# One TensorE loop in place of 31 written-out attention blocks, and SyncE's transfers in another order

## The chip, the core and the metric

One core of one Trainium2 chip runs the kernel. Its engines are TensorE (PE, with its weight loads PEld), VectorE (DVE), ScalarE (ACT), GpSimd (POOL) and SyncE (SP, which here only issues transfers). The metric is the device time of one launch in microseconds. Three launches of the kernel before took 3831.78, 3839.14 and 3843.75 us, median 3839.14.

## The reference, cut to what matters

A transformer layer in float32: attention whose keys and values are shortened by two, then a feed-forward part. Batch 8, 2048 positions, 256 channels, 16 heads of 16 channels, hidden width 1024.

```python
q = x @ q_w.T + q_b                                   # [8, 2048, 256]
xd = conv(x, stride 2, depthwise, width 3) + conv_b   # [8, 1024, 256]
k, v = xd @ k_w.T + k_b, xd @ v_w.T + v_b
att = softmax(einsum('bhnd,bhmd->bhnm', q, k) / 4)    # 16 heads
out = einsum('bhnm,bhmd->bhnd', att, v)
x = layernorm(x + out @ out_w.T + out_b)
h = layernorm(x) * ln_gamma + ln_beta
y = silu(h @ dequant(fc1) + fc1_bias)
x = layernorm(x + x + 0.5 * (y @ dequant(fc2) + fc2_bias))
```

## The kernel before

The kernel has three stages. `project` (to 256 us) computes q, k and v and writes them to memory in halves whose sum is the float32 value. `attention` (256 to 2955 us) works through 32 blocks of 512 queries; `finish` does the output projection and the feed-forward part of the same 32 blocks.

In `attention` a block has 4 groups of 4 heads (`G`, `HG`), and a group has 8 steps (`KT`), one for each 128 keys; so a block has 32 steps (`STEPS`), and the stage 1024. In each step TensorE issues, by `one_block` at L661 to L684: four score products of this block's queries and keys (`score`, L606), four products with queries on the partitions for a step 13 ahead (`first`, L592, `LEAD`), whose maxima over the keys VectorE takes (L742), and the product of the exponentials with the values (`weigh`, L618, eight float32 products, each of which the hardware runs as two passes). ScalarE takes the exponentials (L708) between the two. When a group's maxima are complete, VectorE turns them into rows (L758), and SyncE copies those rows into row 48 of `q_s` (`load_max`, L517); the first score product of that group waits for them on the semaphore `m_loaded`. A register holds the block number in the loops of VectorE (L784), ScalarE (L722) and SyncE (L557, four blocks each turn). TensorE had no such loop here: its 32 blocks are written out one after the other, and each wait has a constant. In `project` (L223) and in `finish` (L924, four blocks each turn) TensorE does have loops.

SyncE does its work strictly in order. In a block that is not the last of a batch entry, for each group: wait until the group's scores are made, load the next block's q for this group (`load_q`, 6 transfers), wait for the output in `o_sb`, store it (L539), then `load_max` for the group two ahead. In the last block of a batch entry (every fourth, 7 of them have a successor) the keys and values are replaced too: wait until the group's value products are done (`pv_done`), `load_kv` (7 transfers; that of v has 64-byte pieces), store the output, `load_max`, and only then wait for k and v to land, and `load_q`.

Of the kernel before, what the change touches and what calls it, by code (L numbers as in the profile page):

```python
# [29 lines left out]
NB = B * N // QB  # L30
# [5 lines left out]
KT = NK // P  # L36
G = 4
# [5 lines left out]
STEPS = G * KT  # L43
# [85 lines left out]
def load_q(sp, e, n, g):  # L129

    for h in range(2):
        for r, src in enumerate((e["q_hi_d"], e["q_hi_d"], e["q_lo_d"])):
            heads = src[n][g * HG * D:(g + 1) * HG * D, :].rearrange("(a h d) t -> h d a t", h=2, d=D)
            at = h * HALF + r * D
            sp.dma_start(e["q_s"][g][at:at + D, :, :].bitcast(F32), heads[h]).then_inc(e["q_loaded"][g], 16)


def load_kv(sp, e, b, g):

    for h in range(2):  # L140
        for r, src in enumerate((e["k_hi_d"], e["k_lo_d"], e["k_hi_d"])):
            heads = src[b][g * HG * D:(g + 1) * HG * D, :].rearrange("(a h d) t -> h d a t", h=2, d=D)
            at = h * HALF + r * D
            sp.dma_start(e["k_s"][g][at:at + D, :, :].bitcast(F32), heads[h]).then_inc(e["kv_loaded"][g], 16)
    vs = e["v_d"][b][:, g, :].rearrange("p (a d) -> p a d", d=D)
    sp.dma_start(e["v_s"][g][:, :, :, :].rearrange("p t h c -> p (t h) c")[:, :, 0:D], vs).then_inc(e["kv_loaded"][g], 16)


def load_rows(sp, e, n, j):

    sp.dma_start(e["x_res"][j][:, :, :], e["x_blk"][n]).then_inc(e["in_loaded"][j], 16)
    for c in range(CC):
        heads = slice(c * P // D, (c + 1) * P // D)
        sp.dma_start(e["num"][j][:, c, :], e["o_d"][n][heads, 0:D, :]).then_inc(e["in_loaded"][j], 16)


def load_rden(sp, e, n, j):

    for c in range(CC):
        heads = slice(c * P // D, (c + 1) * P // D)  # L160
        each_row = e["rden_d"][n][heads, :].unsqueeze(1).to_broadcast([P // D, D, QB])
        sp.dma_start(e["rden"][j][:, c, :], each_row).then_inc(e["in_loaded"][j], 16)
# [297 lines left out]
def attention(nc, e):  # L460
    o_d, all_dens, all_rdens, ident, q_s, k_s, v_s, q_loaded, kv_loaded = (
        e[k] for k in ("o_d", "all_dens", "all_rdens", "ident", "q_s", "k_s", "v_s", "q_loaded", "kv_loaded"))
# [10 lines left out]
    with ctx:  # L473
# [13 lines left out]
        scored, exped, pv_done, o_up = (sem(n) for n in ("scored", "exped", "pv_done", "o_up"))  # L487
        den_loaded, rden_up, rden_stored = sem("early_den_loaded"), sem("early_rden_up"), sem("early_rden_stored")
        begun = sem("sp_begun2")
        w_up, w_used, b1_mm, b1_up = sem("w_up"), sem("w_used"), sem("b1_mm"), sem("b1_up")  # L490
        QL, KVL, ML, OS = 6 * 16, 7 * 16, 2 * 16, 16
# [16 lines left out]
        @block.sync  # L508
        def _(sp):
            def load_max(n, g):  # L510

                sp.wait_ge(row_up, 1 + G * n + g + 1)
                sp.wait_ge(begun, 1)
                for h in half_rows:
                    at = h * HALF + KROWS
                    row = q_s[g][at:at + 1, :, :].rearrange("p a (t q) -> p (a t) q", t=TT)
                    sp.dma_start(row.bitcast(F32), max_row[g % 2][h * 2 * TT:(h + 1) * 2 * TT, :]).then_inc(m_loaded[g], 16)  # L517

            def one_block(n, refill, next_kv):
                for g in groups:  # L520
                    if refill and next_kv is None:
                        sp.wait_ge(scored, 4 * (STEPS * n + KT * (g + 1)))
                        sp.wait_ge(begun, 1)
                        load_q(sp, e, n + 1, g)
                    elif refill:
                        sp.wait_ge(pv_done, STEPS * n + KT * (g + 1) + 2)
                        sp.wait_ge(begun, 1)
                        load_kv(sp, e, next_kv, g)
                    if not refill and g == G - 2:

                        sp.wait_ge(rden_up, 1)
                        sp.dma_start(all_rdens[0], dens[0][:, :]).then_inc(rden_stored, 16)
                        sp.wait_ge(rden_stored, 16)
                        for i in two:
                            load_rden(sp, e, i, i)
                    sp.wait_ge(o_up, 1 + G * n + g + 1)
                    sp.wait_ge(begun, 1)
                    heads = o_d[n][g * HG:(g + 1) * HG, :, :].rearrange("h c t -> (h c) t")
                    sp.dma_start(heads, o_sb[g % 2][:, :]).then_inc(o_stored[g % 2], 16)  # L539
                    if g + 2 < G:  # L540
                        load_max(n, g + 2)
                    elif refill:
                        load_max(n + 1, g + 2 - G)
                    if refill and next_kv is not None:
                        sp.wait_ge(kv_loaded[g], KVL * (next_kv + 1))
                        sp.wait_ge(begun, 1)
                        load_q(sp, e, n + 1, g)

            sp.sem_inc(begun, 1)
            for given in (*o_stored, *m_loaded, o_up, row_up, ht_mm, hlo_up, r1_up, x1b_up, hid_up):  # L550
                sp.sem_inc(given, 1)
            load_max(0, 0)
            for g in groups[2:]:
                load_kv(sp, e, 0, g)
                load_q(sp, e, 0, g)
            load_max(0, 1)
            with sp.Fori(0, B - 1) as b:  # L557
                for j in range(BPB):
                    one_block(BPB * b + j, True, b + 1 if j == BPB - 1 else None)
            for j in range(BPB - 1):  # L560
                one_block(BPB * (B - 1) + j, True, None)

            for i in two:
                sp.wait_ge(o_stored[i], 1 + OS * (DEN - 1) * P // H * G // 2)
            for k in range(DEN - 1):
                sp.dma_start(dens[k][:, :], all_dens[k]).then_inc(den_loaded, 16)
            for i in two:
                load_rows(sp, e, i, i)
            one_block(NB - 1, False, None)
            sp.wait_ge(rden_up, DEN - 1)  # L570
            for k in range(1, DEN - 1):
                sp.dma_start(all_rdens[k], dens[k][:, :]).then_inc(rden_stored, 16)
            sp.wait_ge(rden_stored, 16 * (DEN - 1))
            for i in two:
                sp.wait_ge(o_stored[i], 1 + OS * NB * G // 2)

        @block.tensor
        def _(pe):
# [18 lines left out]
            def score(n, s, u):  # L597

                n, s = (n + 1, s - STEPS) if s >= STEPS else (n, s)
                g, t, a, h = s // KT, s % KT, u // 2, u % 2  # L600
                if t == 0 and u == 0:
                    pe.wait_ge(m_loaded[g], 1 + ML * (n + 1))
                skipped = SKIP if s == 0 and u < RING - SKIP else 0
                pe.wait_ge(exped, 4 * (STEPS * n + s) + u + 1 + skipped)
                at = slice(h * HALF, h * HALF + KROWS + 1)
                pe.matmul(bank(s, u)[:, :], k_s[g][at, a, t * P:(t + 1) * P],  # L606
                          q_s[g][at, a, :], start=True, stop=True).then_inc(scored, 1)
# [54 lines left out]
            def one_block(n, more):  # L662
                for s in range(STEPS):
                    ahead = more or s + LEAD < STEPS
                    follow = more or s + 1 < STEPS
                    if follow:
                        score(n, s + 1, 1)
                    if ahead:
                        first(n, s + LEAD, 0)
                        first(n, s + LEAD, 1)  # L670
                    else:
                        again(s, 0)
                    if follow:
                        score(n, s + 1, 2)
                    weigh(n, s, 0)
                    if follow:
                        score(n, s + 1, 3)
                    if ahead:
                        first(n, s + LEAD, 2)
                        first(n, s + LEAD, 3)  # L680
                    else:
                        again(s, 1)
                    if more or s + 2 < STEPS:
                        score(n, s + 2, 0)  # L684
                    weigh(n, s, 1)
                    if not more and ROWS_AT <= s < ROWS_AT + TT:
                        first_rows(s - ROWS_AT)
# [4 lines left out]
                    first(0, part, u)  # L692
            for k in range(HG + 1):
                score(0, k // HG, k % HG)
            for n in range(NB):
                one_block(n, n < NB - 1)
            hidden_bias()
            first_hidden()

# [527 lines left out]
```

## Time and profile before

| | |
|---|---|
| median of three launches | 3839.14 us |
| the profiled launch | 3843.75 us, of which the span from first to last instruction is 3841.9 us |
| mean granted TensorE clock | 0.986 of full speed |
| attention stage, 256 to 2955 us | one block takes 82.9 us |
| instruction packets of TensorE's fetch queue (q8) | 206, 3.38 MB |

Busy time of each engine, and the span cut into 40 slices, each digit a tenth:

```profile
PE 3774.7 (98%) x30812; PEld 1940.1 (50%) x30812; DVE 3464.4 (90%) x4528; ACT 2706.0 (70%) x4969; POOL 843.8 (22%) x553
DVE  9868999999999999999999999999996778787875
ACT  4427888888888888888888888888886333434343
PEclk9978999999999999999999999999999999999999
```

A busy TensorE is not one at its peak, since the ends of matmuls are modelled. Instructions that only move registers, branch, wait on a semaphore or start a transfer are not counted as busy; where a row names an engine with a q (SPq, PEldq), it is of that engine's sequencer, which reads the instructions and hands them to the engine.

### The profile page before, as it was taken

How to read it: one execution, taken by the hardware profiler on the slowest of the kernel's cores; microseconds unless marked ns; L12 is line 12 of the kernel's file. 1: busy time of each engine (PE TensorE's matmuls, PEld its weight loads, DVE VectorE, ACT ScalarE, POOL GpSimd, SP SyncE). 2: the span in 40 equal slices, each digit the busy share in tenths (PEclk: the TensorE clock that was granted, in tenths of full speed). 3: DMA queues.
4: the chain of work that ended last, by engine and by line, in shares of the span. 5: the costliest groups of instructions: out<-in, count | busy, mean ns of one | idle time of the engine just before them, and what ended most of it. 6: DMA issues, size and time to landing. Idle time of an engine off the chain costs nothing. (4 is left out here: it accounts for less than half of the span.)

```text
span 3841.9 us, 86895 instructions
## 1 busy us (share of the span) xinstructions
PE 3774.7 (98%) x30812; PEld 1940.1 (50%) x30812; DVE 3464.4 (90%) x4528; ACT 2706.0 (70%) x4969; POOL 843.8 (22%) x553
## 2 busy tenths in 40 slices
PE   9979999999999999999999999999999999999998
PEld 5643333333333333333333333333334899999998
DVE  9868999999999999999999999999996778787875
ACT  4427888888888888888888888888886333434343
POOL 6520300000000000000000000000001878777785
PEclk9978999999999999999999999999999999999999
DMA  8991125014212410510330151133112222222220
GB/s 297 349 209 52 54 41 73 29 36 65 44 36 40 69 36 30 74 40 29 51 63 31 36 74 35 36 51 58 36 40 79 70 75 78 82 71 87 66 87 28
DMA packets 315572, 272.35 MB, mean 71 GB/s; under 512 B 156593, under 2 KB 225201, under 8 KB 315314
## 3 DMA queue, kind: packets, MB, share of 16 engines
q1 hardware_dynamic: 314194, 264.36, 28.0%
q8 instruction: 206, 3.38, 0.4%
q0 software_dynamic: 1120, 4.19, 0.3%
q14 instruction: 52, 0.43, 0.0%
HBM read 157.30 MB, written 110.10 MB: 70 GB/s over the span
## 5 line engine op out<-in xcount | busy, mean ns | idle before, releaser
L742 DVE TENSOR_REDUCE half_max<-first_ps 128x2 f32<-128x1024 f32 x2038 | 2442.2, 1217 | 85.2 <-PE first_ps L592 56.4
L708 ACT ACTIVATE probs<-score_ps 128x512 f32<-128x512 f32 x4096 | 2209.0, 599 | 409.6 <-PE pv_ps L618 302.0
L606 PE MATMUL score_ps<-q_s,k_s 49*128 49x512 f32 x4096 | 1565.7, 452 | 0.3 <-ACT probs L708 0.3
L592 PE MATMUL first_ps<-k_s,q_s 48*128 48x512 f32 x4076 | 1468.8, 454 | 22.5 <-PEq L189 9.5
L618 PE MATMUL pv_ps<-probs,v_s 128*32 128x256 f32 x16384 | 1317.4, 393 | 6.5
L606 PEld LDWEIGHTS score_ps<-q_s,k_s 49*128 49x128 f32 x4096 | 643.8, 185 | 877.8 <-ACT probs L708 820.0
L618 PEld LDWEIGHTS pv_ps<-probs,v_s 128*32 128x32 f32 x16384 | 323.1, 108 | 748.2 <-issue 634.3
L592 PEld LDWEIGHTS first_ps<-k_s,q_s 48*128 48x128 f32 x4076 | 586.1, 187 | 69.4 <-DVE half_max L742 58.5
L857 POOL TENSOR_TENSOR num<-num,rden 128x1024 f32<-128x1024 f32 x2 | 4.7, 2370 | 2500.9 <-DMA rden<-rden_d 2500.9
L1032 ACT ACTIVATE act_f<-fc_ps,b 128x512 f32<-128x512 f32 x256 | 174.7, 683 | 449.7 <-PE fc_ps L985 447.5
L1109 DVE CAST a_hi<-act_f 128x512 fp32r<-128x512 f32 x256 | 268.9, 1051 | 132.6 <-ACT act_f L1032 132.4
L1161 POOL TENSOR_TENSOR a_lo<-act_f,a_hi 128x512 fp32r<-128x512 f32 x256 | 339.0, 1329 | 86.4 <-DVE a_hi L1109 86.4
L998 PE MATMUL fc_ps<-w_hi,a_hi 128*128 128x256 f32 x1024 | 297.3, 290 | 0.9 <-DVE r L1095 0.9
L998 PE MATMUL fc_ps<-w_hi,a_lo 128*128 128x256 f32 x1024 | 289.6, 283 | 0.0
L998 PE MATMUL fc_ps<-w_lo,a_hi 128*128 128x256 f32 x1024 | 289.2, 282 | 0.0
L985 PE MATMUL fc_ps<-h_hi,w_hi 128*128 128x512 f32 x512 | 204.2, 399 | 10.2 <-ACT act_f L1032 5.6
L985 PE MATMUL fc_ps<-h_lo,w_hi 128*128 128x512 f32 x512 | 202.5, 396 | 0.0
L985 PE MATMUL fc_ps<-h_hi,w_lo 128*128 128x512 f32 x512 | 201.8, 394 | 0.0
L998 PEld LDWEIGHTS fc_ps<-w_hi,a_hi 128*128 128x128 f32 x1024 | 195.5, 191 | 8.7 <-POOL a_lo L1161 1.1
L998 PEld LDWEIGHTS fc_ps<-w_lo,a_hi 128*128 128x128 f32 x1024 | 195.6, 191 | 7.8
L998 PEld LDWEIGHTS fc_ps<-w_hi,a_lo 128*128 128x128 f32 x1024 | 195.5, 191 | 0.0
L1157 POOL TENSOR_TENSOR rstd<-var_e,minus_half 128x4 f32<-128x4 f32 x94 | 99.1, 1055 | 133.8 <-DVE var_e L1069 133.7
(108 smaller groups left out, 2558.0 us busy)
## 6 DMA issues: line engine op xcount, KB each, us to landing
q_s<-q_hi_d SPq DMA_DIRECT2D x512, 64.0 KB, 2.1
o_d<-o_sb SPq DMA_DIRECT2D x128, 256.0 KB, 2.1
x_t<-x_c_in SPq DMA_DIRECT2D x32, 512.0 KB, 5.5
q_hi_d<-q_hi SPq DMA_DIRECT2D x32, 512.0 KB, 4.3
q_lo_d<-q_lo SPq DMA_DIRECT2D x32, 512.0 KB, 4.7
k_s<-k_hi_d SPq DMA_DIRECT2D x128, 128.0 KB, 4.2
q_s<-q_lo_d SPq DMA_DIRECT2D x256, 64.0 KB, 2.1
x_res<-x_in SPq DMA_DIRECT2D x32, 512.0 KB
```

The source lines that it names most:

```text
L592: done = pe.matmul(first_ps[keys][:, h, :], q_s[g][at, a, t * P:(t + 1) * P], k_s[g][at, a, keys * 512:(keys + 1) * 512], start=True, stop ...
L606: pe.matmul(bank(s, u)[:, :], k_s[g][at, a, t * P:(t + 1) * P], q_s[g][at, a, :], start=True, stop=True).then_inc(scored, 1)
L618: last = pe.matmul(pv_ps[h * VC:(h + 1) * VC, queries], v_s[g][:, t, h, :], probs[s % 2][:, h, queries], start=t == 0 and part == 0, stop= ...
L708: nc.scalar.activation(probs[s % 2][:, u, :], bank(s, u)[:, :], ACT.Exp).then_inc(exped, 1)
L742: dve.reduce_max(half_max[g % 2][:, :, a * TT + t, keys], first_ps[keys][:, :, :], AX.X)\
L857: pool.tensor_tensor(num[j][:, :, :], num[j][:, :, :], rden[j][:, :, :], ALU.mult).then_inc(attn_up, 1)
L985: last = pe.matmul(fc1_ps[f % 2][:, :], w[:, c, cut], h[:, c, :], start=i == 0, stop=i == len(pairs) - 1)
L998: last = pe.matmul(fc2_ps[t // 2][:, t % 2, :], a[j][:, f, cut], w[:, f, :], start=f == 0 and i == 0, stop=f == FC - 1 and i == 2)
L1032: nc.scalar.activation(act_f[f % RING][:, :], fc1_ps[f % 2][:, :], ACT.Silu, bias=b1[:, f:f + 1]).then_inc(act_up, 1)
L1109: dve.tensor_copy(a_hi[j][:, f, :], act_f[f % RING][:, :]).then_inc(ahi_up, 1)
L1157: pool.tensor_tensor(rstd[k][:, :], var_e[k][:, :], minus_half[:, :], ALU.pow).then_inc(pw[k], 1)
L1161: pool.tensor_tensor(a_lo[j][:, f, :], act_f[f % RING][:, :], a_hi[j][:, f, :].bitcast(F32), ALU.subtract)\
```

## The change

On SyncE, `load_max` for the next group now stands at the head of a group's turn and no longer behind the store of the group before. In blocks without new keys that gives the same order as before. In the last block of a batch entry, `load_q` and the wait for k and v ahead of it now come before the store of the output, and so before the next `load_max`; and the `load_max` that belonged to the end of a loop turn now stands behind the branch. On TensorE, a loop with the block number in a register (`Fori`) replaces 31 of the 32 written-out blocks; only the last stays by itself.

```diff
             def one_block(n, refill, next_kv):
                 for g in groups:
-                    if refill and next_kv is None:
-                        sp.wait_ge(scored, 4 * (STEPS * n + KT * (g + 1)))
+                    if g + 1 < G:
+                        load_max(n, g + 1)
+                    elif refill:
+                        load_max(n + 1, 0)
+
+                    if refill:
+                        if next_kv is None:
+                            sp.wait_ge(scored, 4 * (STEPS * n + KT * (g + 1)))
+                        else:
+                            sp.wait_ge(pv_done, STEPS * n + KT * (g + 1) + 2)
+                            sp.wait_ge(begun, 1)
+                            load_kv(sp, e, next_kv, g)
+                            sp.wait_ge(kv_loaded[g], KVL * (next_kv + 1))
                         sp.wait_ge(begun, 1)
                         load_q(sp, e, n + 1, g)
-                    elif refill:
-                        sp.wait_ge(pv_done, STEPS * n + KT * (g + 1) + 2)
-                        sp.wait_ge(begun, 1)
-                        load_kv(sp, e, next_kv, g)
...
                     sp.dma_start(heads, o_sb[g % 2][:, :]).then_inc(o_stored[g % 2], 16)
-                    if g + 2 < G:
-                        load_max(n, g + 2)
-                    elif refill:
-                        load_max(n + 1, g + 2 - G)
-                    if refill and next_kv is not None:
-                        sp.wait_ge(kv_loaded[g], KVL * (next_kv + 1))
-                        sp.wait_ge(begun, 1)
-                        load_q(sp, e, n + 1, g)
...
-            load_max(0, 1)
...
-            for n in range(NB):
-                one_block(n, n < NB - 1)
+            with pe.Fori(0, NB - 1) as n:
+                one_block(n, True)
+            one_block(NB - 1, False)
```

TensorE's instructions in two steps in the middle of a block; ISA and REGISTER_ALU rows are instructions that compute the value of a wait in a register. Before:

```order
L618 MATMUL pv_ps<-probs,v_s 32x256 x4
L606 MATMUL score_ps<-q_s,k_s 128x512
L592 MATMUL first_ps<-k_s,q_s 128x512 x2
L606 MATMUL score_ps<-q_s,k_s 128x512
L618 MATMUL pv_ps<-probs,v_s 32x256 x4
```

With the change, in the loop:

```order
L602 REGISTER_ALU
L604 MATMUL score_ps<-q_s,k_s 128x512
L588 REGISTER_ALU
L590 MATMUL first_ps<-k_s,q_s 128x512 x2
L602 ISA
L604 MATMUL score_ps<-q_s,k_s 128x512
L616 MATMUL pv_ps<-probs,v_s 32x256 x4
L693 REGISTER_ALU
L693 COMPARE_AND_BRANCH
```

The matmuls stand as they did; three register instructions came between them, and these nine rows are the end of the loop's body, with its branch. In all the body has 512 matrix products, 130 REGISTER_ALU, 71 ISA, 4 semaphore instructions and the branch.

SyncE at the end of the last block of a batch entry, from the transfer of v on. Before:

```order
L146 DMA v_s<-v_d 128x32x16
L539 ISA
L539 DMA o_d<-o_sb 128x512
L512 REGISTER_ALU
L517 DMA q_s<-max_row 1x8x128 x2
L135 ISA
L135 DMA q_s<-q_hi_d 16x2x512 x2
L135 DMA q_s<-q_lo_d 16x2x512
L135 ISA
L135 DMA q_s<-q_hi_d 16x2x512 x2
L135 DMA q_s<-q_lo_d 16x2x512
L557 REGISTER_ALU
```

With the change:

```order
L146 DMA v_s<-v_d 128x32x16
L135 ISA
L135 DMA q_s<-q_hi_d 16x2x512 x2
L135 DMA q_s<-q_lo_d 16x2x512
L135 ISA
L135 DMA q_s<-q_hi_d 16x2x512 x2
L135 DMA q_s<-q_lo_d 16x2x512
L546 ISA
L546 DMA o_d<-o_sb 128x512
L555 REGISTER_ALU
L555 COMPARE_AND_BRANCH
```

The six q transfers moved ahead of the store, and the two `max_row` transfers are gone from here: they are the first of the next turn, behind the branch:

```order
L555 ISA
L517 DMA q_s<-max_row 1x8x128 x2
L528 ISA
L135 ISA
L135 DMA q_s<-q_hi_d 16x2x512 x2
```

Ahead of the change the first rows of a turn were those of the wait for the scores and of the q transfers.

## Rows read from the trace of the kernel before

Columns of a window: start and end, length, busy us (count) of PE, PEld, DVE, ACT and POOL, granted TensorE clock, share of the DMA engines, GB/s.

**Rows 1.** Windows: common block, last block of a batch entry: busy us, clock.
```profile
1041.20:1124.10 82.90, 82.47 (x770) 31.09 (x770) 80.36 (x85) 70.92 (x133) 0.00 (x0) 1.00 0.11 33
875.20:958.20 83.00, 82.61 (x770) 31.06 (x772) 80.44 (x85) 71.00 (x133) 0.00 (x0) 1.00 0.52 67
```

**Rows 2.** Timeline of PE at a block boundary: start, us, line, operation.
```profile
1039.73 0.50 PE L606 MATMUL score_ps<-q_s,k_s 49*128 49x512 f32 x1
...
1040.97 0.50 PE L606 MATMUL score_ps<-q_s,k_s 49*128 49x512 f32 x1
...
1042.33 0.49 PE L606 MATMUL score_ps<-q_s,k_s 49*128 49x512 f32 x1
```

**Rows 3.** The page's group of value products on TensorE, with its count.
```profile
L618 PE MATMUL pv_ps<-probs,v_s 128*32 128x256 f32 x16384 | 1317.4, 393 | 6.5
```

**Rows 4.** Transfers by queue, 400 to 2880 us: packets, MB, share.
```profile
q8 instruction: 180, 2.95, 0.5%
```

**Rows 5.** The same, 3008 to 3108 us: first turn of TensorE's finish loop.
```profile
q8 instruction: 6, 0.10, 0.4%
```

**Rows 6.** The same, 3108 to 3774 us: its other turns; the only queue.
```profile
q1 hardware_dynamic: 38928, 50.86, 22.7%
issues: line engine op xcount, KB each, median us to landing
```

**Rows 7.** The same, 972 to 1304 us: one turn of SyncE's loop.
```profile
q14 instruction: 5, 0.04, 0.0%
```

**Rows 8.** SyncE's loop branch, 970 to 976 us: ns, first and last start.
```profile
L557 SPq COMPARE_BRANCH  x1: 50/50/50, 972.1 to 972.1; - x1
L557 SPq FUSED_REGOPS  x1: 68/68/68, 974.5 to 974.5; - x1
```

**Rows 9.** Transfers by queue, 972 to 976 us: packets, MB, share.
```profile
q14 instruction: 2, 0.02, 1.5%
q8 instruction: 1, 0.02, 1.5%
```

**Rows 10.** TensorE's finish loop branch, and the timeline behind it.
```profile
L924 PEldq COMPARE_BRANCH  x1: 208/208/208, 3444.7 to 3444.7; - x1
...
3446.75 0.39 PE L985 MATMUL fc_ps<-h_hi,w_hi 128*128 128x512 f32 x1
```

**Rows 11.** TensorE's blocking wait at L604, and weight loads behind it.
```profile
L604 PEldq EVENT_SEMAPHORE  x1: 51/51/51, 1037.4 to 1037.4; - x1
...
1037.92 0.16 PEld L618 LDWEIGHTS pv_ps<-probs,v_s 128*32 128x32 f32 x8 [0.24 <-issue]
```

**Rows 12.** Timeline of SyncE in the last block of a batch entry.
```profile
895.96 0.33 SPq L144 DMA_DIRECT2D k_s<-k_hi_d  x1
...
899.39 5.08 SPq L539 DMA_DIRECT2D o_d<-o_sb  x1
905.26 1.38 SPq L517 DMA_DIRECT2D q_s<-max_row  x2
906.99 1.04 SPq L135 DMA_DIRECT2D q_s<-q_hi_d  x2
...
909.55 0.37 SPq L135 DMA_DIRECT2D q_s<-q_lo_d  x1
```

**Rows 13.** Weight load of the score product that needs a group's maxima.
```profile
912.77 0.18 PEld L606 LDWEIGHTS score_ps<-q_s,k_s 49*128 49x128 f32 x1
```

**Rows 14.** Two `max_row` transfers, and the last window in which they moved.
```profile
884.64 1.34 SPq L517 DMA_DIRECT2D q_s<-max_row  x2
...
886.60:886.85 0.25, 0.25 (x8) 0.00 (x0) 0.25 (x2) 0.25 (x1) 0.00 (x0) 1.00 0.07 17
```

**Rows 15.** Windows with TensorE's clock, columns as in rows 1.
```profile
290.00:320.00 30.00, 30.00 (x172) 9.79 (x168) 17.79 (x20) 16.34 (x29) 0.00 (x0) 0.50 0.08 23
330.00:377.00 47.00, 46.82 (x440) 17.60 (x440) 45.48 (x48) 40.16 (x76) 2.04 (x3) 1.00 0.13 37
...
2987.00:2988.60 1.60, 0.00 (x0) 0.00 (x0) 1.31 (x3) 0.74 (x2) 1.60 (x2) 1.00 0.00 0
```

## The prediction, as put on record before the changed kernel ran

> **What bounds the kernel now.** I read the windows first, by stage. In attention a block of 32 steps takes 82.9 us; TensorE is busy 82.5, VectorE 80.4, ScalarE 70.9 of it, and a block in which new keys are loaded takes no longer than a common one (83.0) [rows 1]. TensorE and VectorE are both near full, so the timeline has to say who leads. TensorE's score products that open a half step start at 1039.73 and 1040.97, 1.24 us apart, with something running all the time between; the next comes 1.36 later, since the value product waits there for ScalarE's copy of a group's output [rows 2]. Thus the attention stage runs at TensorE's own pace, and whatever stops TensorE is paid in full. What can stop it: the reading of its instructions, and the semaphores it waits on. The busy shares show neither, so the queues and the branches come next.
>
> **How instructions reach TensorE.** In a step there are 4 score and 4 `first` products of one pass and 8 value products of two: 16384 records over 1024 steps are 16 [rows 3]. That is 24 matmuls and 24 weight loads, 48 instructions, 1536 in a block, and some 12 waits. In 400 to 2880 us, 29.9 blocks, queue q8 fetched 180 packets, 6.02 in a block: a packet of 16.4 KB is a page of 257 instructions (256, since counts of this sort come in powers of two) [rows 4]. Pages are fetched one ahead: as the sequencer enters one page, the next is fetched.
>
> Which loops stay in the buffer is to be read from two loops that exist now. TensorE's finish loop has 1406 instructions (all such counts are of the program, each pass of a product two), 5.5 pages; it touches 6 and reads 1 ahead. Six packets are fetched around its first turn [rows 5], none in the other six turns [rows 6]: the buffer holds at least 7 pages. SyncE's loop has pages of 8.2 KB, 128 instructions, and 460 instructions, which touch 4 pages, and one is read ahead. That loop fetches 5 pages in each turn [rows 7], so its buffer doesn't hold 5, and after the branch it gets nothing until a page is there: branch at 972.1, next instruction at 974.5, a stall of 2.4 us [rows 8].
>
> The new body on TensorE has 512 products (256 of one pass, 256 of two: 1536 instructions), 201 register instructions, 4 waits and a branch: 1742, 6.8 pages. In front of it stand 563 instructions, 2.2 pages, and the body ends at 2305, a little beyond page 9: it touches 8 pages (2 to 9) and reads number 10 ahead, 9 in all. No row shows a buffer of 8 or 9. SyncE's holds at most 4 small pages; twice that number, with large pages, would be 8 here. I take it that 9 don't fit and that each of the 30 backward jumps (31 turns) stalls as SyncE's does.
>
> The Trainium skill (Runtime: NRT & Kernel Launch, Instruction fetch mechanics) gives TensorE 128 KiB, 2048 instructions, in blocks of 16 KiB. By that size as a count of instructions the body of 1742 fits, and the first term below would be nothing; by blocks it is 8, one less than the 9. The same section says that a taken jump stalls if its target is outside a window of two pages; by rows 5 and 6 this trace disagrees, as a loop of six pages jumps back six times without a packet.
>
> **What a jump costs.** Stall: 2.4 us from SyncE's row [rows 8]. TensorE's page is twice as large: between 972 and 976 us, q14's two packets took 1.5% of 16 engines' 4 us, 0.48 us each, q8's one took 0.96 [rows 9]; plus 0.5. The branch itself takes 0.2 [rows 10]. Sum 3.1 us. Against it stands what is queued: TensorE's branch at 3444.7 is followed by the first product from beyond it at 3446.75 (its weight load 0.1 earlier), without a gap, so the sequencer was 1.9 us ahead, 33 instructions as I count them [rows 10]. In attention 33 instructions last 33 x 82.9 / 1548 = 1.8 us; I take 1.7, as a blocking wait stands 3.5 us before the boundary. The gap is 3.1 - 1.7 = 1.4 us; I add 0.1 for the register instruction that opens the body, and give 0.2 back, for part of the two waits behind the boundary (1.36 for 1.24 is one) would be over by then [rows 2]. So 1.3 us, times 30 = 39 us. Bounds: a stall of 2.4 less 1.9 is 0.5, 15 us in all; a cover of only 1.1 gives 2.0, 60 us. The finish loop now touches 7 pages, with its page ahead 8; if 8 don't fit, six jumps cost about 1.2 each, 7 us, in the upper bound only.
>
> The 201 register instructions take 32 to 73 ns; with 37 that is 7.4 us of the sequencer in a block. It has the time: behind the blocking wait that ends at 1037.47, 2 instructions of the score product and 15 of the value product had been handed on when the last of the eight weight loads began at 1037.97, 29 ns each at most [rows 11]. 1536 x 29 ns + 7.4 = 52 of 82.9 us. Cost nothing; the queue in front of the array hides it. If that cover were gone, the 7.4 us would count for each block.
>
> **SyncE.** In common blocks the order of transfers is the same. In the 7 blocks with new keys, count from the first k transfer, K = 895.96. The q transfers start when k and v have landed, at 906.99, K + 11.0, and end at 909.92, K + 14.0 [rows 12]; over the 28 groups the start is K + 10.8 to 12.9, with a median of 11.2. Before, the store and `max_row` stood ahead of that wait, `max_row` at K + 9.3. Now: q until K + 14.1, the store (0.4, no longer 5.1, since v's small pieces no longer fill the queue), some 0.5 of registers and waits, and `max_row` at K + 15.0. It lands 2.1 us after the first of its two begins: begun at 884.64, last moved in 886.60 to 886.85 [rows 14]. So K + 17.1. TensorE needs it at 912.77, K + 16.8 [rows 13]. Late by 0.3 in the median, by up to 2 where v is late, and by nothing in the third group, whose need is 0.5 later: on average some 0.35 over 22 groups, 8 us. The fourth is another matter: its `max_row` stands behind SyncE's branch, whose 2.5 us [rows 8] make it 3 us late; six times 3.0 = 18 us. What waits then is TensorE's sequencer; behind it stand the value product, and by it ScalarE and VectorE. Sum 26 us. Bounds: landing 0.7 sooner and only the six at 2.0, 12 us; six at 4 and the others at 1, 46 us. The later store costs nothing, its buffer is next written two groups, 41 us, on; the earlier q is needed 3 steps into the second next group and gains nothing.
>
> **Sum.** 39 + 26 = 65 us. The profiled launch took 3843.75, span 3841.9; it was the slowest of the three, and its time plus 65 is 3909. Counted from the median, 3839 + 65 = 3904 us. I predict 3904; by the bounds of both terms (27 to 113) this case reaches from 3866 to 3952.
>
> **Rivals.**
> - The body stays in the buffer, and only SyncE's part is paid: 3839 + 26 = 3865 us. For it: fewer than 2048 instructions, and no packet in the finish loop's turns. Against: 9 pages, and SyncE's loop with one page too many refetches all of them.
> - No change, the other side: the buffer holds 9 pages, and `max_row` lands in time, as SyncE has room for it in its queue and its pages return more quickly than in the trace. One mechanism: both are waits with a deadline, 1.8 us of queued work and K + 16.8. It decides if landing plus order stay below them: 3839 us. Against it, the branch's 2.5 us alone make the fourth group late.
> - The clock falls. At 290 to 320 us the clock stood at 1.2 GHz with TensorE busy all the time in this same mix, 172 matmuls in 30 us; at 2.4 GHz there are 440 in 47 [rows 15]. So the level, once lost, comes back slowly here: those 30 us hold work for 18, a loss of 12 us a fall. If each of the six 3 us gaps brings one, +70: 3975 us; if all 30 jumps do, +350: above 4250. For it: the mix is slow to win the clock back. Against: a gap of 1.6 us (2987 to 2988.6) left it at 2.4 GHz [rows 15].
> - The sequencer binds, as its queue can't be filled with register instructions between: 31 x 7.4 = 229 us, 4069 us. Against: the 29 ns.
>
> **Chances.** Forecast 0.62; buffer holds 0.12; clock falls 0.12; no change 0.08; sequencer binds 0.03; a gain that I don't see, for instance from fewer instruction packets, 0.03. Range 3850 to 3980: it leaves out no change, any gain, the bound sequencer and the worst of the clock. The forecast's own range is 3866 to 3952. A difference under 0.3% (12 us) can't be told from none: faster 0.03, same 0.09, slower 0.88.
>
> **What would show it.** Page step: in attention q8 must fetch packets through all blocks (some 9 a block if a jump empties the buffer); a count near 10 for the whole stage means that the loop fits. Jump: a gap of about 1.4 us on TensorE every 84 us, behind L693's branch. SyncE: TensorE idle some 3 us before a score product, six times, 17 us after the end of a block with new keys, at a wait in L602. Registers: the 1.24 us half step must stay. Wrong would be a block time of 82.9, a longer half step, or a clock of 0.5 inside attention.

## The result: 10% slower, by a clock that falls at every jump

The changed kernel takes 4238.78 us in the median of four launches, 4221.61 to 4267.73; the kernel before, run beside it, took 3836.93. The ratio is 1.105, with a 95% interval of 1.099 to 1.112. The prediction of 3904 us had the sign and missed the size by 335 us, far outside its range. A launch more than 1.5% above the fastest of the same kernel is counted as slow and left out of every median and ratio below; that is one launch each of e2 (4258.08 us) and e3 (4258.05).

The profiled launch of the changed kernel took 4254.52 us. Its page, first the busy times, then three of the slices and two of the queues:

```profile
span 4252.4 us, 92903 instructions
PE 4086.9 (96%) x30812; PEld 2016.1 (47%) x30812; DVE 3480.7 (82%) x4528; ACT 2730.3 (64%) x4969; POOL 844.4 (20%) x553
DVE  9878787887888889888888787888889677778885
ACT  4437776776777778777777776777778633333333
PEclk9979888897898999889888798899889999999999
q8 instruction: 296, 4.85, 0.5%
q14 instruction: 52, 0.43, 0.0%
```

TensorE runs the same 30812 products and is busy 4086.9 us for 3774.7. DVE and ACT have their old busy times, thinned out. The line to read is PEclk: in the attention stage, 9 throughout before, there are 7s and 8s now. It isn't idle time that was added, for the greater part; the same products last longer.

Here is where that starts, at the boundary of the third turn. First the branch of TensorE's new loop over the whole trace (ns least, median and most; first and last start), then TensorE's timeline and that of its weight loads, then windows with the columns of rows 1:

```profile
L693 PEldq COMPARE_BRANCH  x31: 83/3739/8065, 367.8 to 3273.5; - x31
...
463.07 0.49 PE L604 MATMUL score_ps<-q_s,k_s 49*128 49x512 f32 x1
...
464.31 0.49 PE L604 MATMUL score_ps<-q_s,k_s 49*128 49x512 f32 x1
...
464.98 0.64 PE L616 MATMUL pv_ps<-probs,v_s 128*32 128x256 f32 x8
468.50 0.75 PE L604 MATMUL score_ps<-q_s,k_s 49*128 49x512 f32 x1 [2.88 <-issue]
...
464.31 0.18 PEld L604 LDWEIGHTS score_ps<-q_s,k_s 49*128 49x128 f32 x1 [0.41 <-ACT probs L707]
...
463.00:465.60 2.60, 2.60 (x28) 0.92 (x24) 2.22 (x3) 2.14 (x4) 0.00 (x0) 1.00 0.25 74
465.60:468.50 2.90, 0.02 (x4) 0.01 (x1) 0.69 (x1) 1.11 (x2) 0.00 (x0) 1.00 0.50 164
468.60:509.60 41.00, 41.00 (x228) 13.31 (x228) 23.79 (x24) 22.09 (x39) 0.00 (x0) 0.50 0.06 17
520.00:560.00 40.00, 39.82 (x378) 15.03 (x374) 39.03 (x42) 34.42 (x65) 0.00 (x0) 1.00 0.11 35
```

What the reader is to see: the branch takes 3.7 us where the finish loop's took 0.2 [rows 10]. TensorE is empty for 2.88 us. During the gap the clock is still granted in full; at its end it falls to 1.2 GHz and stays there for 41 us, with TensorE busy in every one of them. It does 228 products in 41 us there, 5.56 a microsecond, and 9.45 at 2.4 GHz (378 in 40): **each microsecond at 1.2 GHz loses 0.41**. The branch's first and last start are 2905.7 us apart with 30 turns between, 96.9 a turn for 82.9 [rows 1].

Counted over the trace's clock record, the clock fell 33 times between the first jump and the end of attention and stood at 1.2 GHz for 792 us in all. With that the 410 us by which the span grew add up:

| part | worked out | us |
|---|---|---|
| gaps at 30 jumps | 7.2 at the first, 2.8 on average at the other 29 | 88 |
| late `max_row` | 11 gaps of 0.7 to 1.7 | 13 |
| time at 1.2 GHz in attention | 792 x 0.41 | 325 |
| the stage's start | clock back after 61 us for 85 in the trace of before | -10 |
| sum | measured 410 | 416 |

### The profile page after: what moved, and what is told of

It reads as the page before. It is cut to its first block and busy times, and to the rows that moved or that the text cites. A ratio compares the mean times of both kernels' runs of the same rounds, so it can differ in the third digit from the quotient of the medians.

```text
span 4252.4 us, 92903 instructions
## 1 busy us (share of the span) xinstructions
PE 4086.9 (96%) x30812; PEld 2016.1 (47%) x30812; DVE 3480.7 (82%) x4528; ACT 2730.3 (64%) x4969; POOL 844.4 (20%) x553
## 5 line engine op out<-in xcount | busy, mean ns | idle before, releaser
L707 ACT ACTIVATE probs<-score_ps 128x512 f32<-128x512 f32 x4096 | 2232.6, 598 | 786.6 <-PE pv_ps L616 422.9
L604 PE MATMUL score_ps<-q_s,k_s 49*128 49x512 f32 x4096 | 1729.1, 496 | 103.2 <-issue 85.2
L590 PE MATMUL first_ps<-k_s,q_s 48*128 48x512 f32 x4076 | 1635.0, 497 | 20.9 <-PEq L189 9.7
L616 PE MATMUL pv_ps<-probs,v_s 128*32 128x256 f32 x16384 | 1472.9, 435 | 4.4
L604 PEld LDWEIGHTS score_ps<-q_s,k_s 49*128 49x128 f32 x4096 | 706.7, 206 | 1122.3 <-ACT probs L707 994.7
L616 PEld LDWEIGHTS pv_ps<-probs,v_s 128*32 128x32 f32 x16384 | 337.9, 113 | 848.5 <-issue 660.2
L590 PEld LDWEIGHTS first_ps<-k_s,q_s 48*128 48x128 f32 x4076 | 654.4, 207 | 59.4 <-DVE half_max L741 48.3
L301 PE MATMUL q_ps<-x_t,wq 128*128 128x512 f32 x256 | 117.9, 604 | 9.0 <-DMA wv<-wv_t_in 9.0
```

Source lines behind the costliest of these rows:

```text
L301: last = pe.matmul(q_ps[h][:, :], wq[:, c, h * P:(h + 1) * P], x_t[j][:, c, :], start=c == 0, stop=c == CC - 1)
L590: done = pe.matmul(first_ps[keys][:, h, :], q_s[g][at, a, t * P:(t + 1) * P], k_s[g][at, a, keys * 512:(keys + 1) * 512], start=True, stop ...
L616: last = pe.matmul(pv_ps[h * VC:(h + 1) * VC, queries], v_s[g][:, t, h, :], probs[s % 2][:, h, queries], start=t == 0 and part == 0, stop= ...
L707: nc.scalar.activation(probs[s % 2][:, u, :], bank(s, u)[:, :], ACT.Exp).then_inc(exped, 1)
```

## The experiments

Medians; the ratio is to the kernel before, measured beside each run (its median there lies between 3833.26 and 3837.23 us), and for e2 and e3 it leaves out the traced launch too, so that it is a little below that of the medians. Turn length is read from first and last start of the loop's branch. Falls and their total length are counted in the clock record of the traced launch between 330 us and the end of attention. Of the gaps, e1's row leaves out two small ones of 0.5 and 0.7 us, and e2's row a dozen late `max_row` of up to 1.9 us.

| run | us | ratio | 95% | TensorE's gaps | falls | us at 1.2 GHz |
|---|---|---|---|---|---|---|
| e1_fit | 3911.18 | 1.019 | 1.016 to 1.023 | 6 of 2.1 to 3.0 | 6 | 75 |
| e2_fit_shifted | 4190.79 | 1.090 | 1.086 to 1.094 | 30 jumps, 2.5 to 4.0 | 31 | 669 |
| e3_loop_alone | 4151.60 | 1.079 | 1.073 to 1.084 | 30 jumps, 2.6 to 3.3 | 30 | 618 |
| e4_transfers_alone | 3934.61 | 1.026 | 1.022 to 1.030 | 13 of 0.6 to 4.6 | 9 | 150 |
| e5_small_loop_old_transfers | 3844.11 | 1.003 | 1.002 to 1.004 | none | 0 | 0 |
| e6_pause_1_6us | 3843.11 | 1.002 | 1.001 to 1.003 | 30 of 0.5 | 0 | 0 |
| e7_pause_2_3us | 3951.72 | 1.030 | 1.028 to 1.033 | 30 of 1.2 to 1.4 | 8 | 201 |
| e8_pause_3_9us | 4205.85 | 1.097 | 1.094 to 1.099 | 30 of 2.8 to 3.0 | 30 | 727 |
| e9_two_blocks_a_turn | 4029.32 | 1.050 | 1.046 to 1.055 | 14 jumps, 3.7 to 4.4 | 14 | 311 |
| e10_filled_start | 3839.74 | 1.001 | 1.000 to 1.002 | none | 0 | 0 |

(The first jump has a gap of 6.9 to 7.2 us in e2 and e3 as in the changed kernel.)

### Does the body stay in the buffer if it is one page smaller? (e1, e2)

The loop and the new transfers stay. TensorE's body is made smaller by counting in larger steps, so that two waits share a register, and by leaving out a wait that repeats the one before it (not shown here):

```diff
-                    pe.wait_ge(first_used, 2 * (STEPS * n + part) + keys + 1)
+                    pe.wait_ge(first_used, 4 * STEPS * n + (4 * part + 2 * keys + 2))
...
-                pe.wait_ge(exped, 4 * (STEPS * n + s) + u + 1 + skipped)
+                pe.wait_ge(exped, 4 * STEPS * n0 + (4 * s0 + u + 1 + skipped + SAME))
...
-                        .then_inc(first_used, 1)
+                        .then_inc(first_used, 2)
...
-            pe.sem_inc(exped, RING)
+            pe.sem_inc(exped, RING + SAME)
...
+        SAME = 4 * LEAD - 4
```

> The changed kernel, loop and transfers as there, but TensorE's loop body made smaller by counting only: VectorE counts first_used by 2 and exped starts 48 higher, so that one register serves a wait on each, and the wait of the value product that repeats the one before it is left out. 1742 instructions become 1677, and by the program's counts the body ends at 2240 in place of 2305: it touches 7 pages (2 to 8) and reads one ahead, 8 in all, in place of 8 and 9. My theory now: a loop of at most 8 pages stays in the buffer; then no packets on q8 inside the 31 turns (some 15 in the whole attention stage in place of 9 a turn), L693's branch falls from 3.7 us to about 0.2, no gap at the jumps and no fall of the clock there. What stays is SyncE's part: six late max_row with a gap of 1.3 us each (8 us) and a fall of the clock behind most of them (in the changed kernel's trace 25 us at 1.2 GHz on average, of which some 0.42 are lost, 10 us each): 3839 + 8 + 60 = 3905, 3860 to 3930. Rival A (a backward jump refetches whatever the body's size): 4230, as the changed kernel. Rival B (the clock falls by something in the looped code itself, its register instructions between the products, and not by the gaps): the packets go, the gaps go (88 us), and the falls stay, above 4100.

Measured: 3911 us. The rows are the loop's branch, the windows of a stretch without a fall and of the fall at 646 us, and the wait for `max_row` over the whole run (us, times, longest):

```profile
L696 PEldq COMPARE_BRANCH  x31: 83/215/222, 372.5 to 2924.9; - x31
...
330.00:640.00 310.00, 306.83 (x2856) 115.17 (x2854) 298.72 (x314) 263.10 (x491) 34.54 (x24) 1.00 0.29 59
646.20:656.30 10.10, 10.10 (x60) 3.09 (x58) 5.44 (x5) 6.45 (x12) 0.00 (x0) 0.50 0.14 48
...
PE score_ps L606 <- DMA q_s<-max_row: 20.5, 19, 3.0
```

The branch is back at 0.2 us, q8 moved no packet at all from 400 to 2880 us, and four jumps pass inside the first window at full clock. So neither the jump as such nor the register instructions cost the time. The 3911 us lie in the expected range, but by luck in their parts: I had put 8 us on idle time and 60 on the clock, and the trace has 20.5 us of waiting and 75 us at 1.2 GHz, which cost 31.

e2 has the same body, with 140 satisfied waits ahead of the loop that move it back by 70 instructions, across one page boundary:

```diff
+            for _ in range(140):
+                pe.wait_ge(first_used, 4)
             with pe.Fori(0, NB - 1) as n:
```

> The same body of 1677 instructions as the smaller loop, moved back by 70 instructions (satisfied waits ahead of the loop, executed once, about 4 us), so that it ends at 2310 by the program's counts and touches 8 pages and one ahead again. My theory: every jump refetches 9 pages, the branch takes 3.7 us, the gap is 2.9 and the clock falls once a turn: 4235, between 4200 and 4280. Rival A (size in instructions, 2048, decides, not pages): it stays in the buffer as the other does, 3910. Rival B (something in the looped code lowers the clock): the same time as the unshifted one, whatever that is, but for the gaps.

Measured: 4191 us, below the expected 4200 to 4280 and far from the 3910 of the rival that counts instructions. Its branch, and q8 from 400 to 2880 us:

```profile
L698 PEldq COMPARE_BRANCH  x31: 83/3724/7940, 378.6 to 3237.1; - x31
...
q8 instruction: 234, 3.83, 0.7%
```

In (2880 - 400) / 95.3 = 26 turns that is 9 packets a turn, the whole of the body and the page ahead. One page more or less decides over 280 us; the length in instructions is the same. By the program's counts 8 pages stay and 9 don't. That agrees with the block size of 16 KiB and the 128 KiB for TensorE in the Trainium skill (Runtime: NRT & Kernel Launch, Instruction fetch mechanics), read as 8 blocks of which one is the page ahead. It doesn't agree with the two-page window of the same section: e1's body of 7 pages jumped back 30 times without a packet. Its advice to unroll is borne out by the changed kernel, and not by e5 below.

### Which half of the change costs what? (e3, e4, e5)

e3 is the kernel before with TensorE's loop alone; e4 is the kernel before with all of SyncE's lines of the change and nothing else. e3, whole, and the core of e4:

```diff
-            for n in range(NB):
-                one_block(n, n < NB - 1)
+            with pe.Fori(0, NB - 1) as n:
+                one_block(n, True)
+            one_block(NB - 1, False)
```

```diff
                 for g in groups:
+                    if g + 1 < G:
+                        load_max(n, g + 1)
+                    elif refill:
+                        load_max(n + 1, 0)
...
+                            sp.wait_ge(kv_loaded[g], KVL * (next_kv + 1))
+                        sp.wait_ge(begun, 1)
+                        load_q(sp, e, n + 1, g)
...
-                    if g + 2 < G:
-                        load_max(n, g + 2)
-                    elif refill:
-                        load_max(n + 1, g + 2 - G)
```

> The kernel before with the loop on TensorE alone; SyncE's order as before. My theory: 30 jumps, each with a gap of 2.9 us and some 24 us at 1.2 GHz behind it, of which 0.42 are lost: 30 x (2.9 + 10) = 390, so 3839 + 390 = 4229, 4190 to 4250; no idle time of TensorE at max_row. Rival (SyncE's late max_row carries a good part, through falls of the clock of its own): 4150 or less.

Measured: 4152 us, below the expected range of 4190 to 4250 and 2 us above the rival's bound of 4150. The rival was right in part: `max_row` does carry some of the whole, 97 us by e4. The traced launch's branch is that of the changed kernel:

```profile
L695 PEldq COMPARE_BRANCH  x31: 83/3752/7659, 367.6 to 3187.9; - x31
```

The falls are 30, as many as jumps, and there is no other. What was over-estimated is their length: 618 us, 20.6 each, where I had taken 24 from the changed kernel. How long a fall lasts is spread widely, 3.4 to 44 us in one trace and in the same mix of products; so is the time, 4124 to 4169 in three launches. By block, its length goes as 85.6 us + 0.41 for each microsecond at 1.2 GHz (a line through the 30 blocks of the trace), 2.7 of it the gap.

> The kernel before with SyncE's new order alone; TensorE unrolled as before, q8 at 6 packets a block. My theory: max_row late at some 6 to 12 places in the blocks with new keys, 1.3 us of idle TensorE each, and after most of them the clock at 1.2 GHz for some 25 us, 10 us each: 3839 + 8 + 60 = 3905, 3865 to 3930. What I had predicted for it without the clock was 26 us, 3865. Rival (max_row's gaps were made late by the changed block lengths only and are hidden here): 3839.

Measured: 3935 us, 97 more than before, just above the expected range. Together the two halves give 314 + 97 = 411 us, and the whole change 402: they are nearly additive. In e4 the gaps sum to 25 us and the clock's part to 150 x 0.41 = 62:

```profile
PE score_ps L604 <- DMA q_s<-max_row: 25.7, 17, 4.6
```

The step that I had predicted for SyncE can be read in e1, where the jump doesn't disturb it. SyncE's branch and the next instruction, then SyncE's and TensorE's timelines around the first of the six places:

```profile
L556 SPq COMPARE_BRANCH  x1: 50/50/50, 639.3 to 639.3; - x1
L556 SPq FUSED_REGOPS  x1: 65/65/65, 642.2 to 642.2; - x1
...
638.81 0.37 SPq L547 DMA_DIRECT2D o_d<-o_sb  x1
642.32 1.40 SPq L518 DMA_DIRECT2D q_s<-max_row  x2
...
644.98 0.49 PE L606 MATMUL score_ps<-q_s,k_s 49*128 49x512 f32 x1 [3.02 <-DMA q_s<-max_row]
```

The branch at 639.3 is followed by 2.9 us in which SyncE gets no instruction; `max_row` starts at 642.32, and TensorE stands idle for 3.02 us. Six gaps like this of 2.1 to 3.0 us, and 20.5 us of waiting in 19 places, are what was forecast as six times 3.0 and 26 us. The price is 3911 - 3844 = 67 us (e1 less e5), since a fall of the clock stands at each of the six gaps: 20.5 of waiting and 75 x 0.41 = 31 are 51 of it, a start of the stage that ran 14 us longer at 1.2 GHz in e1's trace is 6 more, and some 10 are open.

> The body of 1677 instructions that stayed in the buffer, with SyncE's order as in the kernel before. In the run with the small loop and the new transfers, a block without a late max_row took 83.1 us for 82.9, and all six falls of the clock stood at late max_row. My theory: no gap and no fall between 330 us and the end of attention, 31 x 0.15 = 5 us more than before, 3842 (3830 to 3855, since the clock's first rise, at 320 us in the trace of before, moves by some 20 us from run to run). Rival (the loop gives something back, as 10 instruction packets stand for 190): 3825 or less.

Measured: 3844 us. Its branch, and the stage in one window:

```profile
L698 PEldq COMPARE_BRANCH  x31: 83/215/222, 365.8 to 2858.5; - x31
...
400.00:2800.00 2400.00, 2379.08 (x22188) 892.97 (x22188) 2327.63 (x2425) 2047.99 (x3813) 13.40 (x8) 1.00 0.24 45
```

A turn is (2858.5 - 365.8) / 30 = 83.1 us for 82.9, at full clock throughout. The loop costs 0.2 us a turn if it fits, and the 178 packets that it saves from 400 to 2880 us (2 for the 180 of [rows 4]) give nothing back.

### Is it the jump or the idle time that lowers the clock? (e6, e7, e8)

These three are the kernel before, written out, without loop or moved transfers. Satisfied waits hold TensorE's sequencer at 30 block boundaries; two go into one instruction, 0.106 us each. The code shown is e6's; e7 has 44 in place of 30, e8 74.

```diff
             for n in range(NB):
                 one_block(n, n < NB - 1)
+                if n < NB - 2:
+                    for _ in range(30):
+                        pe.wait_ge(exped, 1)
```

> The kernel before, unrolled, with no change but 15 satisfied waits on TensorE at each of 30 block boundaries, 0.106 us each on its sequencer as the run with the shifted loop shows: 1.6 us. Some 1.0 us of queued products stand ahead of it, so the gap should be 0.6 us and the price 30 x 0.6 = 18 us with no fall of the clock: 3855. Rival (any pause brings a fall): 30 x (0.6 + 8.5) = 270 more, 4110.

> The same with 22 satisfied waits at each boundary, 2.3 us of the sequencer, a gap of about 1.3 us; the late max_row of the changed kernel had gaps of 1.2 to 1.3 us and falls behind them, one of 1.07 us none. My theory: falls behind most of the 30 gaps, 20 us at 1.2 GHz each, of which 0.41 are lost: 3839 + 30 x 1.3 + (15 to 30) x 8.5 = 4000 to 4130. Rival (it is the loop's jump and its reading of instructions that lowers the clock, an idle array does not): 3839 + 39 = 3878.

> The same with 37 satisfied waits at each boundary, 3.9 us of the sequencer as the jump's branch takes, with no jump and no packets but the usual 6 or 7 a block: a gap of 2.9 us. My theory: a fall behind every one of the 30 gaps, 20 us at 1.2 GHz each, 3839 + 30 x (2.9 + 8.3) = 4175, 4120 to 4230, as the loop alone (4160). Rival (the jump, not the idle time, lowers the clock): 3839 + 88 = 3927.

Measured: 3843, 3952 and 4206 us. e6 was expected at 3855 and lies 10 us above its own before of 3833. One boundary of e6 and its whole stage:

```profile
1035.88 0.47 PE L606 MATMUL score_ps<-q_s,k_s 49*128 49x512 f32 x1 [0.48 <-issue]
...
330.00:2900.00 2570.00, 2544.45 (x23760) 957.90 (x23752) 2485.71 (x2600) 2196.85 (x4084) 34.61 (x24) 1.00 0.24 47
```

Two boundaries of e7, and a window behind each:

```profile
632.10 0.46 PE L606 MATMUL score_ps<-q_s,k_s 49*128 49x512 f32 x1 [1.23 <-ACT probs L711]
716.24 0.47 PE L606 MATMUL score_ps<-q_s,k_s 49*128 49x512 f32 x1 [1.42 <-ACT probs L711]
...
632.10:640.00 7.90, 7.90 (x76) 3.05 (x76) 7.06 (x6) 6.25 (x12) 0.00 (x0) 1.00 1.17 121
717.80:725.00 7.20, 7.20 (x44) 2.27 (x44) 4.16 (x5) 4.00 (x9) 0.00 (x0) 0.50 0.00 0
```

One boundary of e8 with the windows of its gap, of the stretch behind it and of one at full clock, and q8 from 400 to 2880 us:

```profile
465.65 0.47 PE L606 MATMUL score_ps<-q_s,k_s 49*128 49x512 f32 x1 [2.84 <-issue]
...
462.90:465.70 2.80, 0.05 (x2) 0.08 (x2) 0.59 (x1) 1.09 (x2) 0.00 (x0) 1.00 0.25 95
466.60:497.30 30.70, 30.70 (x176) 9.79 (x168) 18.67 (x20) 16.60 (x30) 0.00 (x0) 0.50 0.04 12
500.00:540.00 40.00, 39.85 (x378) 15.12 (x376) 38.97 (x42) 34.24 (x65) 0.00 (x0) 1.00 0.10 31
...
q8 instruction: 161, 2.64, 0.5%
```

e8, inside its expected range, settles it. No loop, no jump, no instruction packet beyond the usual, and its windows read like those of the changed kernel; 30 gaps of 2.8 to 3.0 us bring 30 falls and 373 us more. The rival that the jump's reading lowers the clock expected 3927. With gaps of 0.5 us there is no fall in 30; with 1.2 to 1.4 us, 8 in 30. For e7 I had expected a fall behind at least half, 4000 to 4130 us; 3952 lies between that and the rival's 3878.

Among e7's gaps the longer ones had most of the falls: 6 of the 9 of 1.29 us and more, 2 of the 21 of 1.26 and less. Length alone doesn't decide, though. Over the traces of all twelve kernels, counting TensorE's gaps that begin at full clock between 330 us and the end of attention, and the falls that begin inside a gap or within 4 us of its end: none of 66 gaps of 0.3 to 0.9 us brought a fall, all 143 above 1.8 us did, and of the 47 between them 18 did, one of 0.99 us among them (e4), while one of 1.57 in the changed kernel did not. What decides in that middle the runs don't show.

### Does the loss go with the number of jumps? (e9)

```diff
-            for n in range(NB):
-                one_block(n, n < NB - 1)
+            with pe.Fori(0, NB // 2 - 1) as m:
+                one_block(2 * m, True)
+                one_block(2 * m + 1, True)
+            one_block(NB - 2, True)
+            one_block(NB - 1, False)
```

> The loop on TensorE alone with two blocks in its body: 3480 instructions, 15 turns, 15 backward jumps for 30; SyncE's order as before. My theory, by the loop alone (30 gaps of 2.9 us, 618 us at 1.2 GHz, of which 0.41 are lost, 3839 to 4160): half of it, 3839 + 160 = 4000, 3950 to 4060, with 15 falls of the clock. Rival (the larger body has a price of its own, by its register instructions or more packets in each block): 4160 or near it.

Measured: 4029 us, inside the range. (15 turns have 14 jumps, one fewer than I wrote.) That is 192 us above its own before, 13.7 for each of 14 jumps, where e3 pays 314 / 30 = 10.5: fewer jumps cost less, but not quite in proportion. Two launches, 4010 and 4049, don't tell how much of the difference is the spread in the falls' lengths. Its branch, and TensorE behind one of them:

```profile
L695 PEldq COMPARE_BRANCH  x15: 83/4737/5234, 451.2 to 2946.0; - x15
...
633.48 0.49 PE L606 MATMUL score_ps<-q_s,k_s 49*128 49x512 f32 x1 [3.78 <-issue]
```

The branch is 1.0 us longer than the 3.7 of e3. In e3 the read of the page ahead starts some 2 us before the branch and is over; here it starts 0.6 us behind the branch's start, the target's page follows 0.4 later, and execution goes on when both are there. So the stall may depend on where in a page the branch stands too. That is read from start times alone; that it makes the branch longer is not shown, as no run varied it by itself.

### A version that beats the kernel before? (e10)

The clock stands at 1.2 GHz from 235 to 320 us in the trace of before, some 64 us of it in attention. e10 puts 16 products whose result nobody reads between those that VectorE paces there:

```diff
                 for u in range(4):
                     first(0, part, u)
+                    if u % 2:
+                        pe.matmul(pv_ps[:, :], q_s[0][0:KROWS, 0, 0:P], k_s[0][0:KROWS, 0, 0:512], start=True, stop=True)
```

> The kernel before with 16 further products on TensorE (512 columns into pv_ps, which nothing reads before its first use) between the paced products of 256 to 275 us, where TensorE idles 0.34 us of each 1.13 and the clock stands at 1.2 GHz until 320. They add nothing to the result. Theory: the clock comes back earlier with less idle time; in the traces so far it stood low 51 to 85 us from 235 us on, and each microsecond less gives 0.41 back in the continuous part: 5 to 12 us, 3830. Rival (the products delay the paced ones by 0.1 to 0.2 us each and the clock comes back when it did): 3841.

Measured: 3840 us, a ratio of 1.001: no change, as the rival said. In its one trace the clock came back after 58 us from 237, within the 51 to 85 of the other runs. Neither this nor the small loop beats the kernel before, and nothing else that was run does.

## Why the prediction was wrong, step by step

**What bounds attention**: right. TensorE sets the pace, and each gap came through but for 0.2 to 0.3 us of it, as gaps of 2.9 us cost 2.7 a block in e3 and those of 0.5 us 0.2 in e6 (a block takes 83.1 us for 82.9).

**Pages**: right, with luck in one step. 9 packets a turn, all pages refetched, 9 pages too many and 8 not. That the limit is 8 was taken from twice SyncE's number, and no row spoke for it; e1 and e2 show it. The finish loop kept its pages (no q8 packet between 3540 and 4190 us), as the bound of 7 us for it allowed.

**What a jump costs: mis-sized.** The gap was forecast as 1.3 us and is 2.8. Two terms of that sum failed. The stall was taken as SyncE's 2.4 plus 0.7, and the branch takes 3.7, with 0.2 behind it. And the cover was taken as 1.7 us of queued work "as a blocking wait stands 3.5 us before the boundary"; it is 1.0. e6 to e8 have nearly the same cover, 1.1: pauses of 1.6, 2.3 and 3.9 us leave gaps of 0.5, 1.2 to 1.4 and 2.8 to 3.0. The weight load at 464.31 [0.41 <-ACT probs] points to the reason: ScalarE holds up the score products' weight loads in nearly every half step, 2033 waits in the 2048 half steps of the stage, the last time just before the branch, so that the sequencer has only the rest of the last half step in hand:

```profile
PEld score_ps L604 <- ACT probs L707: 994.7, 2033, 2.2
```

The 1.9 us of [rows 10] come from a loop in another stage. No run varied this wait by itself. The step cost 88 us for 39, and it also lifted the gap from where few falls are to where all are.

**The clock: the step that decides.** I gave the rival with a fall at all 30 jumps a price of "+350: above 4250", and that is nearly what happened (4239; 4254.5 in the profiled launch), but the clock's case as a whole only a chance of 0.12. The step that failed is the term that the sum doesn't have: a fall of the clock behind a gap was put at nothing, on the evidence of one gap of 1.6 us that left the clock at 2.4 GHz [rows 15]. In its place the runs show 30 falls behind 30 gaps of 2.8 to 3.0 us without any loop (e8), and 325 of the changed kernel's 410 us.

The trace of before had rows that spoke for the clock's case, within 35 us ahead of that gap. First what runs ahead of a gap of 2.60 us, the gap and the windows to both sides of its start; then the wait of 5.6 us that ends at 2983.06, and the window around its end:

```profile
2951.85 3.27 PE L649 MATMUL first_ps<-col,w_f 128*128 128x1 f32 x28
2957.72 1.94 PE L659 MATMUL first_ps<-ident,hid 128*128 128x128 f32 x8 [2.60 <-ACT hid L727]
...
2950.00:2955.00 5.00, 5.00 (x50) 3.96 (x42) 3.74 (x10) 0.60 (x1) 2.88 (x2) 1.00 0.42 159
2955.00:2960.00 5.00, 2.06 (x10) 1.60 (x9) 1.07 (x3) 2.98 (x6) 0.45 (x1) 0.54 0.01 4
...
PE fc_ps L985 <- ACT act_f L1032: 5.6, 1, 5.6
2982.00:2984.00 2.00, 0.94 (x2) 0.83 (x3) 0.96 (x1) 1.58 (x3) 2.00 (x3) 0.67 0.01 4
```

By the clock record the first fall begins at 2955.4, only 0.2 us into the gap of 2.60 us and behind some 3 us of one-column products, so the gap alone doesn't explain it. The second begins at 2982.7, 5.2 us into its gap. Both show that the clock does fall where TensorE idles for microseconds; neither could price a gap of 1.3 or 3 us in the mix of attention, for which the trace of before has no instance. A gap of 1.6 us that doesn't bring a fall proves little, as e7 shows: at 1.2 to 1.4 us 22 gaps of 30 don't either. The forecast priced six gaps of 3 us on SyncE's side at 18 us without asking what the clock does in them. The price of a fall was nearly right: 12 us forecast from [rows 15], 325 / 33 = 10 measured.

The Trainium skill (TensorE: Matmul & The Clock Gate, HAM oscillation — how this bites in real kernels) describes this: a loop whose wait in every turn puts the engine back to the low clock pays the transition in every turn. e3 and e8 agree, 30 falls in 30 turns. It counts the penalty as half of the time at the low clock. Here it is 0.41 of it (5.56 products a microsecond for 9.45, not for 11.1), and the measured value was used above; no run shows why.

**SyncE**: the mechanism was right, six gaps behind the branch, and the idle time nearly: in e1 16.6 us for 18 in the six and 4 for 8 in the others. Its price was not: 67 us (e1 less e5) to 97 (e4), for the same reason, the falls of the clock.

**Registers**: right. Where the clock is full, the half step is 1.24 us as before (463.07 to 464.31 in the changed kernel), and e5's turn is 0.2 us longer.

## What to carry over

Where TensorE sets the pace, don't price a gap by its length alone: in this mix of products 0.5 us cost 0.3 or less, 1.3 us cost 4 us on average (118 over 30), and 2.9 us cost 12 (373 over 30), most of it in the 20 to 25 us of half clock that follow. So read each idle stretch of TensorE in the trace of before together with the granted clock of the next microseconds, all of them and not one. A loop on TensorE is free (0.2 us a turn) if its pages and the one ahead stay in the buffer, here 8 of 256 instructions; count pages touched by the body where it stands, not instructions.

## What the runs showed of the hardware that I had not expected

- 70 instructions of padding ahead of a loop cost 280 us (e1 to e2), by moving its last six instructions onto one more page.
- Reading ahead starts before the sequencer is at the boundary. In the changed kernel q8 reads the page behind the body some 2 us before the branch, though by the program's counts only the branch itself stands on the body's last page.
- A fall of the clock lasts 3.4 to 44 us in the same continuous mix, so that launches of one kernel differ: e3's three span 1.1%, those of the kernel before beside them 0.4%.
- The first jump of the loop takes 7.7 to 8.1 us, twice the others, in the changed kernel, e2 and e3, and 0.2 where the body fits. Why is open.
- Also open: what makes a gap of 1 to 1.7 us bring a fall or not, and why the clock comes back after 3 us in one block and after 44 in another.
